# A depthwise 3x3 convolution on TensorE: nine diagonal products per tile against three products over replicated rows on four column groups

**Trace summary.** One profiled execution on the slowest core, in us unless ns is written; L12 is line 12 of the kernel. 1 busy time (PEld: TensorE's weight loads), 2 busy tenths in 40 slices (PEclk: granted clock), 3 DMA queues, 4 the chain that ended last, 5 costly groups with the idle time before them and its releaser, 6 DMA issues.

```text
span 14138.6 us, 163967 instructions
## 1 busy us (share of the span) xinstructions
PE 11234.8 (79%) x33024; PEld 3336.7 (24%) x33024; DVE 13504.3 (96%) x12083; ACT 12099.3 (86%) x24489; POOL 13256.0 (94%) x3076
## 2 busy tenths in 40 slices
PE   7778878788787878778777878777787877887787
PEld 2222222222222222222222222222222222222221
DVE  7999999999999999999999999999999999999999
ACT  7888888888888888888888888888888888888888
POOL 6999999999999999999999999999999999999999
PEclk9888888888888888888888888888888888888887
DMA  5556565556656565556566565655656565656554
GB/s 132 141 138 142 140 149 136 143 137 145 144 141 144 136 146 140 144 139 142 140 146 145 137 146 135 149 138 142 143 138 145 142 144 137 144 140 147 140 140 117
DMA packets 1068261, 1992.06 MB, mean 141 GB/s; under 512 B 123649, under 2 KB 124730, under 8 KB 1067066
## 3 DMA queue, kind: packets, MB, share of 16 engines
q1 hardware_dynamic: 1065786, 1979.41, 58.7%
q10 hardware_dynamic: 1280, 0.02, 0.0%
HBM read 1626.62 MB, written 352.32 MB: 140 GB/s over the span
## 4 chain that ended last, share of the span: by engine, by line
POOL 62%; issue 35%; DVE 1%; ACT 1%; PE 1%; POOLq 0%; ACTq 0%; DMA 0%; SPq 0%; DVEq 0%
POOL hq L973 44%; POOL dbx L965 18%; DVE hq L861 0%; ACT ps_a L592 0%; POOLq L963 0%; ACTq L504 0%; DVE dbx L844 0%; POOLq L972 0%; PE pp L325 0%; PE ps_acc L417 0%; ACT dbx L606 0%; PE pp L361 0%; PE ps_b L405 0%; PE pp L376 0%; DVE pp L820 0%
## 5 line engine op out<-in xcount | busy, mean ns | idle before, releaser
L973 POOL TENSOR_TENSOR hq<-hq,c_rep 128x2048 f32<-128x2048 f32 x2048 | 9264.5, 4537 | 772.6 <-ACT carry L611 767.7
L861 DVE TENSOR_TENSOR_SCAN hq<-ps_a,dbx 128x512 f32<-128x512 f32 x8192 | 9438.2, 1203 | 132.7 <-ACT dbx L606 75.2
L592 ACT ACTIVATE ps_a<-dt_rep,A_neg 128x512 f32<-128x512 f32 x8192 | 5626.1, 687 | 1416.8 <-DVE hq L861 1354.7
L965 POOL TENSOR_TENSOR dbx<-dtx_rep,b_rep 128x2048 f32<-128x2048 f32 (+1 forms) x1024 | 4082.4, 3987 | 88.5 <-DMA dtx_rep<-dtx_d 88.5
L606 ACT ACTIVATE dbx<-ps_a,dbx,carry 128x1 f32<-128x1 f32 x7168 | 2505.5, 350 | 225.8 <-POOL dbx L965 124.2
L844 DVE TENSOR_TENSOR dbx<-dtx_rep,ps_b 128x2048 f32<-128x2048 f32 (+1 forms) x1280 | 2622.9, 2049 | 4.1 <-PE ps_b L405 4.1
L417 PE MATMUL ps_acc<-hq,dsum 128*32 128x512 f32 x16384 | 2339.2, 645 | 166.7 <-POOL hq L973 166.6
L325 PE MATMUL pp<-xin,diag 128*128 128x504 f32 (+3 forms) x4608 | 2212.8, 608 | 6.0 <-ACT diag L637 6.0
L405 PE MATMUL ps_b<-dbl,bsel 41*128 41x512 f32 x2560 | 1481.5, 659 | 465.5 <-DVE dbx L844 289.4
L361 PE MATMUL pp<-x,W_taps 128*128 128x512 f32 x768 | 685.4, 990 | 976.3 <-DVE x L815 630.8
L325 PEld LDWEIGHTS pp<-xin,diag 128*128 128x128 f32 x4608 | 792.8, 189 | 1397.8 <-issue 1397.8
(11 more groups left out here) (117 smaller groups left out, 9990.2 us busy)
## 6 DMA issues: line engine op xcount, KB each, us to landing
dtx_rep<-dtx_d SPq DMA_DIRECT2D x2048, 256.0 KB, 5.5
dt_rep<-dt_d SPq DMA_DIRECT2D x2048, 256.0 KB, 5.7
c_rep<-bc_d SPq DMA_DIRECT2D x1024, 256.0 KB, 5.4
b_rep<-bc_d SPq DMA_DIRECT2D x1024, 128.0 KB, 2.9
dtx_d<-sp SPq DMA_DIRECT2D x256, 512.0 KB, 2.8
dt_d<-dt SPq DMA_DIRECT2D x256, 512.0 KB, 6.0
out<-o SPq DMA_DIRECT2D x128, 512.0 KB, 3.6
xin<-in_x SPq DMA_DIRECT2D x192, 320.0 KB, 8.5
```

The lines of the kernel that those rows point to most:

```text
L592: A(ps_a[:, BANK[i], :], dt_rep[:, q // NQ, g, :], ACT.Exp, scale=A_neg[:, q // NQ, q % NQ, g:g + 1]).then_inc(exp_done, 1)
L861: v.tensor_tensor_scan(hq[:, q % HQ, g, :], ps_a[:, BANK[i], :], dbx[:, slot(q), g, :], 0.0, ALU.mult, ALU.add).then_inc(scan_done, 1)
L965: g.tensor_tensor(dbx[:, slot(q), m:, :], dtx_rep[:, d, m:, :], b_rep[:, c % 2, q % NQ // 2, :].unsqueeze(1).to_broadcast([P, DG - m, T]), ...
L973: g.tensor_tensor(quad, quad, c_rep[:, c % 2, q % NQ, :].unsqueeze(1).to_broadcast([P, DG, T]), ALU.mult).then_inc(cmul_done, 1)
```

**Timings so far.**

- measured time, median of 3: 14144.98 us (14141.27 to 14147.53)
- profiled execution, its own time: 14140.41 us
- its span in the trace: 14138.6 us
- mean granted TensorE clock, share of full speed: 0.873
- VectorE (DVE) busy: 13504.3 us, 96%
- GpSimd (POOL) busy: 13256.0 us, 94%
- ScalarE (ACT) busy: 12099.3 us, 86%
- TensorE (PE) busy: 11234.8 us, 79%
- DMA: moved, mean rate: 1992.06 MB, 141 GB/s

**Reference program.**

```python
# layer 0, per image
pooled = x.mean(axis=(2, 3)); h = relu(bn(pooled @ fc_w.T))
ch_att, sp_att, ke_att = sigmoid(...), sigmoid(...), softmax(...)
agg_w = sum(ke_att * sp_att * od_weight)            # one 3x3 kernel per channel and image
y = depthwise_conv3x3(x * ch_att, agg_w)            # padding 1
y1, y2 = b1_w @ y + b1_b, b2_w @ y + b2_b
x = x + layer_norm_over_channels(gelu(y1) * y2)
# layer 1, per image, tokens = pixels, D_INNER = 256, D_STATE = 16
xh, z = split(x @ W_in); xh = silu(causal_conv_k2(xh))
dt, B, C = softplus(...), ..., ...
h = exp(dt * A) * h + dt * B * xh                   # 256 x 16 states, 4,096 steps
out = ((sum_n h * C) + xh * D) * silu(z) @ W_out
x = x + silu(group_norm(out))
```

**Patch.** The convolution no longer reads `xin`. A new tile `xr` of 96 partitions holds, in its three blocks of 32 partitions, the chunk's rows shifted by -1, 0 and +1 row, for 32 channels at a time; the four channel groups lie one after another in the free dimension. One product then sums the three taps of a column of the 3x3 kernel for one channel group: its weights are 96x32, and its output goes to the 32 partitions of that group. A chunk takes 3 steps (one for each column kw) of 4 products, at u = 11, 12, 13, where it took 9 products at u = 8 to 17. `xr` is loaded by three DMAs per chunk beside the one of `xin`, which now holds 8 rows without neighbours. ScalarE zeroes the row that is missing at the top and at the bottom of an image. The weights are built in more steps: masked taps, a product that moves them to 96 partitions, a copy, and 12 small diagonals at u = 30 and 31 of chunk 5 (9 large ones before, at u = 0 of chunk 6); the attention of the next image is computed one chunk earlier. The replicas of B are held once, not twice, and loaded in two parts later in the queue. The product of `y` for the second half (DVE_Y1) moves from u = 8 to u = 9, behind the VectorE input product of the shared quad.

```diff
--- before.py
+++ after.py
@@ -52,11 +52,11 @@
...
 PE_XH, PE_Z, PE_DBL, PE_DT, PE_OUT = (1, 2), (3, 5), 7, 10, 18
-PE_CONV = (8, 9, 11, 12, 13, 14, 15, 16, 17)
+PE_CONV = (11, 12, 13)
 PE_Y, PE_GC, PE_VAR = 19, 24, 27
...
 ACT_CONV, ACT_GELU, ACT_SQ, ACT_RSTD = 18, 21, 26, 29
-DVE_NORM, DVE_Y1, DVE_DT, DVE_Y0, DVE_GATE = 0, 8, 16, 24, 23
+DVE_NORM, DVE_Y1, DVE_DT, DVE_Y0, DVE_GATE = 0, 9, 16, 24, 23
 GN_STATS, GN_SUM, GN_MOM, GN_RSTD, GN_SCALE, GN_SILU = 24, 25, 25, 27, 28, 29
@@ -78,7 +78,8 @@
...
 
-POOL_CHUNKS, POOL_SLOTS, ATT_CHUNK = (1, 2, 3, 4), (10, 11), CH - 3
+POOL_CHUNKS, POOL_SLOTS, ATT_CHUNK = (1, 2, 3, 4), (10, 11), CH - 4
+TAP_SPREAD, TAP_MM, TAP_KEEP, TAP_DIAG = 24, 26, 28, (30, 31)
 ATT_FC, ATT_H, ATT_MM, ATT_SUM, ATT_EXP, ATT_WTS = 24, 25, 26, 28, 29, 31
@@ -120,7 +121,10 @@
...
         wts = sb("wts", [P, TAPS])
-        diag = sb("diag", [P, TAPS, P])
+        gmask = sb("gmask", [P, GROUPS])
+        wspread = sb("wspread", [P, GROUPS, TAPS])
+        wsel = sb("wsel", [96, GROUPS, 3])
+        diag = sb("diag", [96, 3, GROUPS, DW])
         eps = sb("eps", [P, 3])
@@ -130,7 +134,8 @@
...
 
-        xin = sb("xin", [P, 2, (ROWS + 2) * W])
+        xin = sb("xin", [P, 2, T])
+        xr = sb("xr", [96, GROUPS, T])
         gbuf = sb("gbuf", [P, T])
@@ -142,7 +147,7 @@
...
         dtx_rep = sb("dtx_rep", [P, DI, DG, T])
-        b_rep = sb("b_rep", [P, 2, NB, T])
+        b_rep = sb("b_rep", [P, NB, T])
         c_rep = sb("c_rep", [P, 2, NQ, T])
@@ -181,6 +186,8 @@
...
         first_done = sem("first_done")
+        xr_loaded, rows_zero = sem("xr_loaded"), sem("rows_zero")
+        b_repd = [sem("b_repd_1"), sem("b_repd_3")]
         dt_repd = [sem("dt_repd_0"), sem("dt_repd_1")]
@@ -209,11 +216,22 @@
...
                     sp_e.sem_inc(wait_taken, 1)
-                r0, r1 = max(ROWS * (c % CH) - 1, 0), min(ROWS * (c % CH + 1) + 1, H)
-                d0 = r0 - (ROWS * (c % CH) - 1)
-                sp_e.dma_start(xin[:, c % 2, d0 * W:(d0 + r1 - r0) * W],
-                               x_d[bass.ds(b + c // CH, 1), :, r0 * W:r1 * W].rearrange("o c l -> (o c) l")
+                img = x_d[bass.ds(b + c // CH, 1), :, :]
+                r0 = ROWS * (c % CH)
+                sp_e.dma_start(xin[:, c % 2, :], img[:, :, r0 * W:(r0 + ROWS) * W].rearrange("o c l -> (o c) l")
                                ).then_inc(x_loaded[c % 2], 16)
+
+            def load_shifted(b, c):
+                if not (isinstance(b, int) and b * CH + c == 0):
+                    sp_e.wait_ge(conv_done, b * CH + c)
+                    sp_e.sem_inc(wait_taken, 1)
+                img = x_d[bass.ds(b + c // CH, 1), :, :]
+                r0 = ROWS * (c % CH) - 1
+                for j in range(3):
+                    ra, rb = max(r0 + j, 0), min(r0 + j + ROWS, H)
+                    sp_e.dma_start(xr[DW * j:DW * j + DW, :, (ra - r0 - j) * W:(rb - r0 - j) * W],
+                                   img[:, :, ra * W:rb * W].rearrange("o (g c) l -> (o c) g l", g=GROUPS)
+                                   ).then_inc(xr_loaded, 16)
 
@@ -227,11 +245,17 @@
...
                 for j in range(NJ):
-                    sp_e.dma_start(b_rep[DW * j:DW * j + DW, c % 2, :, :],
-                                   rows[0, j, 1::2, :].unsqueeze(0).to_broadcast([DW, NB, T])).then_inc(bc_repd[c % 2], 16)
-                for j in range(NJ):
                     sp_e.dma_start(c_rep[DW * j:DW * j + DW, c % 2, :, :],
                                    rows[1, j].unsqueeze(0).to_broadcast([DW, NQ, T])).then_inc(bc_repd[c % 2], 16)
+
+            def spread_b(b, c, k):
+                if not (isinstance(b, int) and b * CH + c == 0):
+                    sp_e.wait_ge(bmul_pool, (b * CH + c - 1) * (QUADS // 2) + 3 + k)
+                    sp_e.sem_inc(wait_taken, 1)
+                rows = bc_d[c % 2].rearrange("(k m j) t -> k j m t", k=2, m=NQ)
+                for j in range(NJ):
+                    sp_e.dma_start(b_rep[DW * j:DW * j + DW, k, :],
+                                   rows[0, j, 2 * k + 1, :].unsqueeze(0).to_broadcast([DW, T])).then_inc(b_repd[k], 16)
 
@@ -273,20 +297,27 @@
...
                     load_x(b, c + 2)
+                    load_shifted(b, c + 2)
                 if c in POOL_CHUNKS and end > CH:
...
                     spread_dt(b, c + 1, 0)
+                    spread_b(b, c + 1, 0)
                     spread_dtx(b, c + 1, 1)
+                    spread_b(b, c + 1, 1)
                     spread_dt(b, c + 1, 1)
...
             load_x(0, 0)
+            load_shifted(0, 0)
             load_x(0, 1)
+            load_shifted(0, 1)
             spread_bc(0, 0)
+            spread_b(0, 0, 0)
+            spread_b(0, 0, 1)
             for d in range(DI):
@@ -314,27 +345,30 @@
...
 
-            def conv(b, c, t0, t1):
-                taps = [4, 0, 1, 2, 3, 5, 6, 7, 8]
-                rows = xin[:, c % 2, :].rearrange("p (r w) -> p r w", w=W)
-                acc = pp[:, 2, :].rearrange("p (r w) -> p r w", w=W)
-                for n in range(t0, t1):
-                    kh, kw = divmod(taps[n], 3)
-                    ra, rb = (1 if c % CH == 0 and kh == 0 else 0), (ROWS - 1 if c % CH == CH - 1 and kh == 2 else ROWS)
-                    ca, cb = (1 if kw == 0 else 0), (W - 1 if kw == 2 else W)
-                    last = mm(acc[:, ra:rb, ca:cb], diag[:, taps[n], :], rows[:, ra + kh:rb + kh, ca + kw - 1:cb + kw - 1],
-                              start=(n == 0), stop=(n == TAPS - 1))
-                if t1 == TAPS:
-                    last.then_inc(conv_done, 1)
-
-            def step_conv(b, c, t0, t1):
-                if t0 == 0:
-                    pe.wait_ge(x_loaded[c % 2], 16 * (b * (CH // 2) + c // 2 + 1))
+            def spread_taps(b):
+                pe.wait_ge(diag_ready, 4 * b + 1)
+                for j in range(3):
+                    last = mm(pp[DW * j:DW * j + DW, 1, 64:64 + 3 * GROUPS], dsum[:], wspread[:, :, 3 * j:3 * j + 3],
+                              start=True, stop=True, skip_group_check=True)
+                last.then_inc(diag_ready, 1)
+
+            def step_conv(b, c, kw):
+                if kw == 1:
+                    pe.wait_ge(xr_loaded, 48 * (b * CH + c + 1))
+                    if c % CH == 0 or c % CH == CH - 1:
+                        pe.wait_ge(rows_zero, 2 * b + 2 * (c // CH) + 1 + (1 if c % CH else 0))
                     if c % CH == 0:
-                        pe.wait_ge(diag_ready, b + c // CH + 1)
+                        pe.wait_ge(diag_ready, 4 * (b + c // CH + 1))
                     if not (isinstance(b, int) and b * CH + c < 2):
                         pe.wait_ge(z_done, 2 * (b * CH + c - 1))
-                conv(b, c, t0, t1)
+                ca, cb = (1 if kw == 0 else 0), (W - 1 if kw == 2 else W)
+                for g in range(GROUPS):
+                    acc = pp[DW * g:DW * g + DW, 2, :].rearrange("p (r w) -> p r w", w=W)
+                    rows = xr[:, g, :].rearrange("p (r w) -> p r w", w=W)
+                    last = mm(acc[:, :, ca:cb], diag[:, kw, g, :], rows[:, :, ca + kw - 1:cb + kw - 1],
+                              start=(kw == 1), stop=(kw == 2), skip_group_check=True)
+                if kw == 2:
+                    last.then_inc(conv_done, 1)
 
@@ -448,9 +482,9 @@
...
                     if c + 2 < end:
-                        for k in range(TAPS):
+                        for k in range(3):
                             if u == PE_CONV[k]:
-                                step_conv(b, c + 2, k, k + 1)
+                                step_conv(b, c + 2, (1, 0, 2)[k])
                         if u == PE_Y:
@@ -465,10 +499,14 @@
...
                             att_heads(b + 1)
+                    if c == ATT_CHUNK + 1 and end > CH and u == TAP_MM:
+                        spread_taps(b + 1)
 
...
             att_heads(0)
-            step_conv(0, 0, 0, TAPS)
+            spread_taps(0)
+            for kw in (1, 0, 2):
+                step_conv(0, 0, kw)
             step_y(0, 0)
@@ -476,7 +514,8 @@
...
             step_dt(0, 0)
-            step_conv(0, 1, 0, TAPS)
+            for kw in (1, 0, 2):
+                step_conv(0, 1, kw)
             step_y(0, 1)
@@ -631,11 +670,33 @@
...
 
-            def make_diag(b):
+            def mask_taps(b):
                 act.wait_ge(att_done, b + 1)
-                for k in range(TAPS):
-                    last = A(diag[:, k, :], w["ident"][:], ACT.Identity, scale=wts[:, k:k + 1])
+                for g in range(GROUPS):
+                    last = A(wspread[:, g, :], wts[:], ACT.Identity, scale=gmask[:, g:g + 1])
                 last.then_inc(diag_ready, 1)
+
+            def keep_taps(b):
+                act.wait_ge(diag_ready, 4 * b + 2)
+                A(wsel[:].rearrange("p g k -> p (g k)"), pp[0:96, 1, 64:64 + 3 * GROUPS], ACT.Copy).then_inc(diag_ready, 1)
+
+            def zero_rows(b, c):
+                if not (isinstance(b, int) and b * CH + c == 0):
```

(48 more changed lines are left out.)

**Outcome.** The kernel needs nearly the same time, 0.41% less.

The changed kernel takes 14086.92 us (median, 14085.83 to 14093.21) against 14146.26 us (14141.27 to 14150.48) for the kernel before in the same comparison: ratio 0.9959, 95% interval 0.9946 to 0.9972. It is faster by 59 us, about a quarter of the 225 us that were forecast. VectorE's idle time fell by 33 us, from 634.3 us to 14085.4 - 13484.2 = 601.2 us; its busy time, in which overlapping instructions count once, fell by the other 20 us. The profiled execution has a span of 14085.4 us and a mean granted TensorE clock of 0.814 (0.873 before).

A forecast was written before the change was run, and what follows sets the result against it. VectorE was taken to bound the kernel, busy 13504.3 us of a 14138.6 us span, so only 634 us idle could go. Savings of 165 + 55 + 45 - 40 = 225 us gave 13,920 us, range 13,770 to 14,110 us.

The forecast's parts named there:

- the 225 us that were forecast: Whole kernel: less waiting of VectorE, summed as 165 + 55 + 45 - 40 us.
- the stated range: Whole kernel's time: 13,770 to 14,110 us; faster 0.77, within 0.2% 0.11, slower 0.12.
- The step that put 165 us on this move: VectorE's 204.7 us wait for the sum: y behind the shared input product and one more scan removes about 165 us.
- The step on the softplus: VectorE's 87.2 us softplus wait: dt product no longer behind the first two convolution steps, about 55 us less.
- The step on the diagonals: Scans' 75.2 us wait, 31 times: fits ScalarE's block of nine diagonals; splitting it over two places saves 45 us.
- The 40 us for new waits: Set against the gain: 40 us of new waits from 768 KB more loaded per chunk and B held once.
- nearly all of TensorE's saved work lies off the path: Convolution: TensorE loses about 1,340 us of work, nearly all off the path, since VectorE never waits for the convolution itself.
- its strongest way to be slower: Idler TensorE gets the low clock more often; with later B and dt replicas chunks lose 1 us: 14,400 us; slower 0.12.
- The 768 KB more per chunk: Loads per chunk: 768 KB more, a source of the 40 us of new waits together with B held once.

**Why the prediction was wrong in its size.**

The forecast was 13,920 us, from 225 us less waiting of VectorE; the change gave 59 us, in the direction forecast and within the stated range, but at a quarter of the size.

**The main cause of the gain is the place of y, not the convolution.** Moving the product of y's second half from u = 8 to u = 9, alone, in the kernel before, took it from 14144.4 to 14085.5 us. With everything else changed and y left at u = 8 the kernel took 14191.3 us, slower than before. VectorE's waiting fell by 33 us in the whole change (634.3 to 601.2 us), not by 225.

**The step that put 165 us on this move failed in its size.** It took a wait's total for the time that its removal gives. VectorE's wait for the sum of states did go, 194.5 us at that place, but ScalarE was late there too, after its block of table loads and silus, and had been hidden behind the wait for the sum. The trace of the kernel before held the sign of it: the carry for the scan at u = 9 had ended only 0.92 us before that scan started (median), while the move takes 0.76 us of waiting and y's own 0.69 us away from in front of it. With y moved, the scan at u = 9 waits 107.5 us for ScalarE's carry, the shared product 32.8 us for its selected B, and the softplus wait grows by 12.7 us: 194.5 - 107.5 - 32.8 - 12.7 = 41.5 us less waiting at these places. Another 16.4 us went ahead of VectorE's first instruction of the next image's attention (35.6 to 19.2 us), which makes 58 of the 59 us measured; why that wait fell is open.

**The step on the softplus held.** It said that the dt product comes earlier once two convolution steps no longer stand ahead of it, for 55 us. The softplus wait within the chunks went from 73.1 us to 0, and ScalarE's wait for the dt product from 162.7 to 2.1 us. What did it is the order, not the cheaper products: with the convolution's steps all behind the dt product, but so many of them that TensorE was as busy as in the kernel before (11230.9 and 11234.8 us), the wait was 2.7 us. No run moved the old convolution's first two steps behind the dt product alone, so whether that gives the same gain is open.

**The step on the diagonals failed in its cause.** It read 31 waits of 2.4 us, once per image, as ScalarE's block of nine diagonal writes, and expected 45 us back. These waits do not stand in the chunk where the diagonals are written; 28 of them stand at the first scan after the loop over images returns to its start, and one at its end. There the wait did not shrink but grew, from 77.9 to 110.0 us. Holding B's replicas once, with their loads later in the queue, is what makes it grow: done alone, it took the return's wait from 77.9 to 123.5 us and the kernel from 14144.4 to 14171.3 us. That belongs to the price of the new layout: per partition the diagonals went from 4,608 to 1,536 bytes, `xin` from 5,120 to 4,096 and B from 8,192 to 4,096, which together free the 8,192 bytes that the replicated rows take.

**The 40 us for new waits were too few, and the largest was not among them.** The forecast said that nearly all of TensorE's saved work lies off the path. The work was off the path, but it had kept the clock up. The convolution now takes 2.76 us per chunk where it took 8.7, TensorE stands idle for 5.34 us ahead of the output product, and it is granted 0.53 to 0.64 of full speed over the four scans from there (medians of each of the eight chunks), against 1.00 before, which is to say at the lower of its two levels (1.2 GHz, half of 2.4) for most of that stretch. A pass of the output product takes 1.07 us, not 0.61; ScalarE waits 151.2 us in total for the product ahead of its gelu; and the scans at u = 24 wait 88.9 us that were 0. A run that only adds work shows that the clock is the cause: with the convolution's first step issued seven times, so that TensorE works until dt is ready, the clock there is 1.00, the wait at u = 24 is 0, and the kernel takes 14001.5 us. The clock cost 85 us as the times stand, and about 105 us by the ratios to the kernel before, which took 14146.3 us beside the changed kernel and 14164.5 us beside this run; either is more than the whole gain. The forecast had named the clock, together with later replicas, as its strongest way to be slower, and gave that a small chance instead of a term in the sum. The 768 KB more per chunk that it names are 704 KB, as `xin` became smaller by 64 KB; no wait of VectorE is put down to one of these loads. By the Trainium skill, "TensorE: Matmul & The Clock Gate", Part 1 ("What's actually happening"), the array runs at 1.2 GHz when idle and at 2.4 GHz when busy; the trace agrees, with the same four passes at 1.95 us behind a gap of 0.51 us and at 3.75 us behind one of 5.34 us.

**The parts, as far as runs separate them:** y's place -59 us; B held once +27 us, -32 us together by their sum; the two together measured 14114.8 us, which is -30 us against 14144.4 us and -50 us against the 14164.5 us of the kernel before beside it. The new convolution as it stands is worth -28 us by the times and -10 us by the ratios; it is made of -113 us with TensorE kept busy and +85 us by the clock (+105 us by the ratios). The parts depend on one another: in the changed kernel y's place is worth -104 us (14191.3 to 14086.9), not -59.

What stays open is why B's later loads lengthen the return. In the kernel before the trace puts VectorE's wait there down to ScalarE's carry, and in the run with B alone held once to "issue", which is no releaser that the trace shows. In both the carry that this scan needs had ended 1.7 and 3.2 us before it (means), so it is not what the scan waited for. The mean share of the DMA engines in the two microseconds after VectorE's last instruction goes roughly with it: 0.56 and 2.6 us of wait in the kernel before, 1.00 and 3.6 us in the changed one, 0.97 and 4.1 us with B alone held once. In the changed kernel with y at u = 8, which holds B once as well, the share is 0.70 and the wait 2.6 us. That fits instructions that are loaded through busy DMA engines; no run changed the traffic there and nothing else. By the Trainium skill, "Runtime: NRT & Kernel Launch", section "Instruction fetch mechanics", an engine's sequencer fetches its next page of instructions through a DMA queue of its own, while executing the current one; the page of the profile has two such queues (kind "instruction"), and no run here shows which of their packets the first scan waited for.

**What to carry to other kernels.**

The total of a wait in the profile is not what its removal gives (194.5 us of waiting went here for 59 us): look at what the same engine, or the next one, would meet at that place, because a second producer may be nearly as late. Work that is off the critical path on TensorE is not free to remove when the engine would stand idle ahead of short products that are on it; read the granted clock behind every gap that a change opens. A later place in program order alone did not close the gap here (5.34 and 5.35 us), since nothing made TensorE wait there; more work did (0.51 us), and a dependence that holds slack work back was not tried. Before making a product cheaper, try whether its place in the order is what the next engine waits for. A wait that occurs once per image belongs to a place in the program: find the place before blaming the block of work that also runs once per image.

**What the runs showed of the hardware.**

- Four passes on four column groups cost as much as one (each fp32 product is two passes in the trace): 24 passes with 96x32 weights in 2.76 us, which is 0.46 us for each four, against 1.97 us for four passes with 128x128 weights, 0.49 us each. The Trainium skill, "TensorEngine Tiling (Array Packing)", section "When to Use Tiling", gives four-fold column tiling where the free dimension of the left operand, here the weights, is 32; the trace agrees, with 0.46 us for four.
- Adding 12,192 passes to TensorE (46,944 against 34,752) made the kernel 85 us faster (14001.5 against 14086.9 us; about 105 us by the ratios to the kernel before).
- The effect of the clock alternated between chunks: in the changed kernel the output and channel products were slow enough to hold the gelu up by 1.0 to 1.1 us in chunks 2, 4 and 6 of an image and by 0.3 to 0.4 us in chunks 3, 5 and 7 (means). Chunks 2 and 3 lasted 53.4 and 52.2 us, where both lasted 52.95 us before (medians over the images).
- The return of the loop costs VectorE 2.5 to 4.2 us of waiting (means) once per image, in every kernel run here.
